# Graph network on one core: node work inside the summing loops, comparisons in halves, scatter index on ScalarE

**Profiler page.** How to read it: one execution, slowest core, us unless ns; L and a number is a source line. 1 busy time by engine, 2 the same in 40 slices (tenths; PEclk the granted TensorE clock), 3 DMA queues, 4 the chain that set the end, 5 groups by cost and what they waited for, 6 DMA issues and landing times.

```text
span 8561.6 us, 188480 instructions
## 1 busy us (share of the span) xinstructions
PE 5394.5 (63%) x61437; PEld 4722.7 (55%) x61821; DVE 5189.3 (61%) x10145; ACT 2710.1 (32%) x6903; POOL 4289.9 (50%) x3602
## 2 busy tenths in 40 slices
PE   4666555555555555555655552001599998899994
PEld 4654444444444444444444431000499998799994
DVE  8997777777777777777777745997411112311115
ACT  0135555555555555555555531000100000000000
POOL 3447877777788787877777874002211110011110
PEclk5566777777767777777777755555599998799997
DMA  2124444444444444444444433564299997599995
GB/s 72 38 65 134 134 134 134 134 135 134 134 127 126 135 134 134 134 133 135 134 133 131 125 95 103 243 254 176 102 389 388 387 389 267 203 389 389 388 389 179
DMA packets 1172866, 1618.50 MB, mean 189 GB/s; under 512 B 967948, under 2 KB 1066067, under 8 KB 1071638
## 3 DMA queue, kind: packets, MB, share of 16 engines
q1 hardware_dynamic: 1051958, 1434.00, 47.0%
q0 software_dynamic: 116944, 78.84, 3.6%
q10 hardware_dynamic: 3600, 102.40, 3.0%
HBM read 1048.50 MB, written 567.95 MB: 189 GB/s over the span
## 4 chain that ended last, share of the span: by engine, by line
PE 31%; issue 21%; POOL 20%; DVE 15%; DMA 8%; ACT 3%; SPq 1%; DVEq 1%; ACTq 1%; POOLq 0%
PE ps L909 23%; POOL by_src L547 19%; DVE arena L1202 7%; DMA by_src<-arena,rank 4%; DMA arena<-comb 3%; DVE arena L1012 2%; PE ps L800 2%; ACT arena L630 1%; ACT arena L610 1%; PE ps L879 1%; PE ps L767 1%; PE ps L786 1%; PE ps L901 1%; PE ps L900 1%; PE ps L861 1%
## 5 line engine op out<-in xcount | busy, mean ns | idle before, releaser
L547 POOL DMA_INDIRECT by_src<-arena,rank x3125 | 3735.1, 1195 | 1001.7 <-issue 898.8
L909 PE MATMUL ps<-arena 128*128 128x192 bf16 x24108 | 2033.3, 246 | 30.2 <-DMA arena<-counts 30.2
L909 PEld LDWEIGHTS ps<-arena 128*128 128x128 bf16 x24108 | 2003.2, 99 | 31.5 <-issue 29.9
L1012 DVE TENSOR_TENSOR arena<-col,arena 128x2048 bf16<-128x2048 bf16 (+2 forms) x1376 | 1678.9, 1220 | 344.7 <-PE ps L800 332.6
L630 ACT CAST arena<-ps 128x784 bf16<-128x784 f32 x1968 | 1596.0, 816 | 200.6 <-PE ps L800 179.9
L786 PE MATMUL ps<-arena 128*128 128x98 bf16 x3125 | 758.2, 243 | 1294.7 <-ACT arena L610 1276.4
L800 PE MATMUL ps<-arena 128*128 128x98 bf16 x15744 | 1340.0, 242 | 0.0
L1012 DVE TENSOR_TENSOR arena<-col_hi,arena 128x1568 bf16<-128x1568 bf16 (+2 forms) x1376 | 1330.6, 967 | 0.0
L578 POOL DMA_INDIRECT summed<-arena,dst_to x246 | 244.7, 995 | 2148.8 <-DVE arena L1365 2118.4
L786 PEld LDWEIGHTS ps<-arena 128*128 128x128 bf16 x3125 | 338.5, 108 | 1657.1 <-ACT arena L610 1647.2
L1358 DVE TENSOR_REDUCE arena<-ps 128x64 f32<-128x192 f32 x246 | 88.0, 358 | 1768.3 <-PE ps L909 1768.3
(11 more groups left out here) (214 smaller groups left out, 5599.2 us busy)
## 6 DMA issues: line engine op xcount, KB each, us to landing
arena<-counts SPq DMA_DIRECT2D x492, 1568.0 KB, 10.3
counts<-arena SPq DMA_DIRECT2D x246, 1568.0 KB
running<-arena ACTq DMA_DIRECT2D x25, 4000.0 KB, 14.5
arena<-comb SPq DMA_DIRECT2D x781, 128.0 KB
arena<-by_src SPq DMA_DIRECT2D x25, 2062.5 KB, 16.5
by_src<-arena,rank POOLq DMA_INDIRECT x3125
arena<-in_edge_attr SPq DMA_DIRECT2D x781, 64.0 KB
arena<-dst_rows SPq DMA_DIRECT2D x246, 64.0 KB, 9.5
```

Of the source, the lines that this page charges most:

```text
L547: nc.gpsimd.indirect_dma_start(out=by_src, out_offset=bass.IndirectOffsetOnAxis(ap=rank[r][:, k:k + 1], axis=0), in_=rows[r][:, k, :], in_ ...
L909: mm = nc.tensor.matmul(ps_out[h], half[h][z][:, k, :], ys[q][:, z * HZ + k, :], start=(z == 0 and k == 0), stop=(z == 1 and k == HZ - 1))
L1012: op = V.tensor_tensor(o, columns[:, :, :].unsqueeze(1).to_broadcast([P, n, m, 2]), key(k).rearrange("p (k e) -> p k e", e=2).unsqueeze(2) ...
```

**Starting point.**

| what | us |
|---|---|
| median of 3 runs (lowest, highest) | 8545.4 (8538.09, 8547.08) |
| profiled execution, its span | 8563.4, 8561.6 |
| ranking stage: first to last start of a scatter | 553.7 to 5239.7 |
| last scatter of sums of the second layer starts | 8441.9 |
| first load of the last node stage issued | 8449.5 |
| TensorE, VectorE, GpSimd busy from 820 to 4900 | 2388.5, 3071.3, 3256.7 of 4080 |
| TensorE busy, granted clock from 7000 to 7400 | 336.2 of 400, 0.78 |
| TensorE busy, granted clock, DMA share from 7400 to 8400 | 1000.0 of 1000, 1.00, 1.00 |

**Computes.**

```python
seg_sum = segment_sum(edge_attr, src, N)                # 400000 edges -> 12500 nodes
seg_max = where(cnt > 0, segment_max(edge_attr, src, N), 0)
h = concat([seg_sum, seg_max, seg_sum / max(cnt, 1), u[batch]])
x = layernorm(x + relu(h @ W1 + b1) @ W2 + b2)
def gcn(x, W, b):                                       # norm = dis[s] * dis[d], self loops added
    return segment_sum((x @ W)[s] * norm[:, None], d, N) + b
x = layernorm(x + gcn(relu(gcn(x, V1, c1)), V2, c2))
```

**Patch.** Five things. (1) The comparisons of the ranking stage (`rank_hots`, `tile_onehots`) are made in two instructions over half the tiles each instead of one. (2) The rank's last step goes from VectorE to ScalarE, two tiles into the next group. (3) The counters are renewed in four fp32 operations instead of five with integers. (4) The low keys have six buffers instead of two and are loaded ahead of the wait for the scatters; the count matmuls are spread evenly over the tiles; the count stores are issued by ScalarE. (5) In both layers a node step is done every seventh block, as soon as its nodes' sums have landed (first after block 32 of 123); only the last step stands behind the loop. The addition of `c2` to `xs` is made ahead of the second layer.

```diff
-            def hots(to, n, key):
+            def hots(to, n, key, parts=1):
+                size = n // parts
                 for k, o, columns, m in ((0, to[0], col2, P), (1, to[1], col2_hi, W)):
-                    op = V.tensor_tensor(o, columns[:, :, :].unsqueeze(1).to_broadcast([P, n, m, 2]),
...
+                    for z in range(parts):
+                        op = V.tensor_tensor(o[:, z * size:(z + 1) * size],
+                                             columns[:, :, :].unsqueeze(1).to_broadcast([P, size, m, 2]),
...
-                tile_hots(s, c).then_inc(b_hot, 1)
+                tile_hots(s, c, 2).then_inc(b_hot, 1)
...
-                V.tensor_scalar(rank[r][:, 0:n], best[:, 0:n], -MARK / LOW, float(LOW), ALU.add, ALU.mult).then_inc(b_pos, 1)
+            def rank_out(s, r):
+                n = members(s, r)
+                act.wait_ge(b_picked, s * RT + (r + 1))
+                nc.scalar.activation(rank[r][:, 0:n], best[r % 2][:, 0:n], ACT.Identity, scale=float(LOW),
+                                     bias=less_mark[:, 0:1]).then_inc(b_pos, 1)
...
-                V.tensor_copy(local_i[:, :], ps_local).then_inc(b_step, 1)
-                V.tensor_scalar(low_i[:, :], local_i[:, :], LOW - 1, None, ALU.bitwise_and).then_inc(b_step, 1)
-                V.tensor_scalar(carried[:, :], local_i[:, :], 8, None, ALU.logical_shift_right).then_inc(b_step, 1)
-                V.tensor_copy(low[1 - c][:, :], low_i[:, :])
-                V.tensor_tensor(high[1 - c][:, :], high[c][:, :], carried[:, :], ALU.add).then_inc(b_seed, 1)
+                V.scalar_tensor_tensor(both[:, :], ps_local, 1.0 / LOW, high[c][:, :], ALU.mult, ALU.add).then_inc(b_step, 1)
+                V.tensor_scalar(whole_up[:, :], both[:, :], -0.5 + 0.5 / LOW, WHOLE, ALU.add, ALU.add).then_inc(b_step, 1)
+                V.tensor_scalar(high[1 - c][:, :], whole_up[:, :], -WHOLE, None, ALU.add)
+                V.scalar_tensor_tensor(low[1 - c][:, :], whole_up[:, :], -WHOLE, both[:, :], ALU.add,
+                                       ALU.subtract).then_inc(b_seed, 1)
...
+        def blocks_with_nodes(eng, step, piece):
+            def seven(s, e, i):
+                for j in range(SW):
+                    step(s * SW + (LAG + j), (e + j) % 2)
+                    piece(j, s, e, i)
+            paired(eng, LAG, lambda b, h, i: step(b, h))
+            paired(eng, LATE, seven)
...
+                def nodes_in(j, s, e, i):            # SyncE
+                    if j == 2:
+                        for h in range(2):
+                            n = (LAG + SW * e + 1 - h) // 2
+                            sp.wait_ge(r_put[h], (s - e) * (8 * SW) + 16 * (q * B_HALF[h] + n))
+                            sp.sem_inc(r_seen, 1)
+                        load(s, e, i)
+                    if j == 4 and q and not (isinstance(s, int) and s == 0):
+                        result_store(s - 1, 1 - e, i)
+                blocks_with_nodes(sp, lambda b, h: counts_in(q, b, h), nodes_in)
...
+                    if j == 3:                        # TensorE, first layer alone
+                        turn_features(s, e)
+                    if j == 4:
+                        hidden(s)
+                    if j == 5:
+                        outputs(s)
...
+                    if j == 2:                        # VectorE
+                        features(s, e, i)
+                    if j == 6:
+                        result(s, e, i)
```

More of the change, by code:

```diff
@@ L56 @@
 JUNITS = BLOCKS * JS
-AFTER = [(j + 1) * ST // JS - (1 if (j + 1) * ST % JS == 0 else 0) for j in range(JS)]
+LAG = BLOCKS - (STEPS - 1) * SW
+LATE = STEPS - 1
+AFTER = [-(-(j + 1) * ST // JS) - 1 for j in range(JS)]
 LOW = 256
 MARK = 2.0 ** 20
+WHOLE = 2.0 ** 23
 HZ = W // 2
@@ L66 @@
 assert LOW - 1 + P * (FIRST[1] - 1) <= 2048 and (SUPER - 1) * ST + FIRST[1] >= COLS and SUPER > BLOCKS
+assert LAG % 2 == 0 and P * LAG >= COLS - 1 + SW * P and LATE % 2
 assert MARK / LOW > 2 * (E + 1) / LOW + P
@@ L149, in build @@
         mask_f = sb("mask_f", [P, P])
+        ident_low = sb("ident_low", [P, P], BF16)
         zeros_b = sb("zeros_b", [P, P], BF16)
@@ L205, in build @@
                   area(28288 + 2 * PAIRS * P, 2 * PAIRS, W, 2, dt=BF16)]
[L206 to L210, removed]
+        lo_row = areas(at, RT, 256, GT, P, dt=BF16)
+        at += RT * 256
+        lot = areas(at, 2, 256, GT, P, dt=BF16)
+        same = areas(at + 512, 2, 256, GT, P, dt=BF16)
+        snap = areas(at + 1024, 2, W // 2, W, dt=F16)
+        at += 1024 + W
         rows = areas(at, RT, GT * ROW, GT, ROW)
         at += RT * GT * ROW
+        both, whole_up = areas(at, 2, W, W)
+        at += 2 * W
         assert at <= BIGW
@@ L241, in build @@
         rank = [sb(f"rank{r}", [P, GT], I32) for r in range(RT)]
-        best = sb("best", [P, GT])
+        best = pair("best", [P, GT])
+        less_mark = sb("less_mark", [P, 1])
         local_i = sb("local_i", [P, W], I32)
@@ L330, in build @@
             "b_looked", "b_ranked", "b_picked", "b_pos", "b_rows", "b_seen"))
-        b_low = [sem(f"b_low{h}") for h in range(2)]
+        b_low = [sem(f"b_low{r}") for r in range(RT)]
         b_attr = [sem(f"b_attr{r}") for r in range(RT)]
@@ L348, in build @@
         r_row = [sem(f"r_row{h}") for h in range(2)]
-        r_half, r_built, r_added, r_run, r_kept = (sem(n) for n in (
-            "r_half", "r_built", "r_added", "r_run", "r_kept"))
+        r_half, r_built, r_added, r_run, r_kept, r_seen = (sem(n) for n in (
+            "r_half", "r_built", "r_added", "r_run", "r_kept", "r_seen"))
         r_put = [sem(f"r_put{h}") for h in range(2)]
@@ L406, in edges_in @@
                 for r in range(RT):
-                    n, h = members(s, r), r % 2
+                    n = members(s, r)
                     if not n:
                         break
+                    if not (isinstance(s, int) and s == 0):
+                        sp.wait_ge(b_lot, s * RT + (r + 1 - RT))
+                    sp.dma_start(lo_row[r][:, 0:n, :], comb[bass.ds(s * ST + r * GT, n), 0:P].unsqueeze(0).to_broadcast(
+                        [P, n, P])).then_inc(b_low[r], 16)
                     if not (isinstance(s, int) and s == 0):
@@ L413, in edges_in @@
                     sp.dma_start(rows[r][:, 0:n, 0:A], tile_rows[:, bass.ds(s * ST + r * GT, n), :]).then_inc(b_attr[r], 16)
[L414 to L427, removed]
             paired(sp, BLOCKS, edges_in)
@@ L476, in result_store, with counts_in, layer @@
                         :, bass.ds(g * SW, SW), :], res[h][:, :, :]).then_inc(m_store[h], 16)
-            def counts_in(q):
-                def load(b, h, i):
-                    if not at_start(b):
[L481 to L488, removed]
+            def counts_in(q, b, h):
+                if not at_start(b):
+                    sp.wait_ge(r_built, b + (q * BLOCKS - 1))
+                sp.dma_start(dst_row[h], dst_rows[bass.ds(b, 1), :].to_broadcast([P, P])).then_inc(r_row[h], 16)
+                for z in range(2):
+                    if not at_start(b):
+                        sp.wait_ge(r_half, b * 2 + (2 * q * BLOCKS - 3 + z))
+                    sp.dma_start(half[h][z].rearrange("p k i -> p (k i)"),
+                                 counts[z][bass.ds(b * P, P), :]).then_inc(r_in[h][z], 16)
+            def layer(q):
+                load = node_load(q + 1)
+                def nodes_in(j, s, e, i):
[8 more added lines that the diff above has]
+                blocks_with_nodes(sp, lambda b, h: counts_in(q, b, h), nodes_in)
+                for h in range(2):
+                    sp.wait_ge(r_put[h], 16 * (q + 1) * B_HALF[h])
+                load(LATE, 1, LATE // 2)
+                if q:
+                    result_store(LATE - 1, 0, LATE // 2)
+                    result_store(LATE, 1, LATE // 2)
             sp.wait_ge(k_scat, 16)
@@ L495, in _ @@
                 sp.wait_ge(m_done, (q + 1) * STEPS)
[L496 to L511, removed]
+                layer(q)
             for h in range(2):
@@ L633, in counts_kept, with counts_out @@
                         "p k (e w) -> p w k e", w=W)).then_inc(j_evac, 1)
+            def counts_out(b, h):
+                act.wait_ge(j_evac, b * JS + JS)
+                for z in range(2):
+                    act.dma_start(counts[z][bass.ds(b * P, P), :],
+                                  hist_s[h][:, z * HZ:(z + 1) * HZ, :].rearrange("p w i -> p (w i)")).then_inc(j_out[h], 16)
+            def rank_out(s, r):
+                n = members(s, r)
+                act.wait_ge(b_picked, s * RT + (r + 1))
+                nc.scalar.activation(rank[r][:, 0:n], best[r % 2][:, 0:n], ACT.Identity, scale=float(LOW),
+                                     bias=less_mark[:, 0:1]).then_inc(b_pos, 1)
             def tiles(s, e, i):
@@ L640, in tiles @@
                     snapshot(s, k)
+                    if k % GT == 2:
+                        if k > GT:
```

(118 more changed lines are left out.)

23 lines of the change are left out of this document (11 added, 12 removed).

**Effect.** Faster: a run takes 4.8% less time than it did.

The change takes 8143.4 us (median of 4 runs, 8120.8 to 8155.8) against 8546.2 us for the kernel before beside it: ratio 0.9524, 95% interval 0.9499 to 0.9549. The profiled execution took 8120.8 us, span 8119.0 us; it is the fastest of the four, so the two traces lie 443 us apart and the medians 403 us.

The account below looks back on a forecast made before the run. GpSimd's scatters were taken to bound the ranking stage (4634 of 4687 us). 8545 less 250 (halved comparisons) less about 120 (layers: 174 - 35 - 55 + 92 - 55) gave 8175 us, range 7980 to 8360.

Parts of the forecast that it names:

- the mechanism of the forecast: Ranking stage: scatters beside VectorE's 1.2 us comparisons end late; half as long comparisons should shorten such waits, 250 us less.
- a third of the 730 us lost: Ranking stage: 0.23 us times 3125 scatters, about 730 us, is lost beside comparisons; a third taken as gain, 250 us.
- the other changes of the ranking stage give almost nothing: Ranking stage: moved rank, fewer counter steps, earlier low keys and spread count matmuls relieve engines that are not the bound.
- The gap between the layers: First node stage: of the 174 us gap, about 35 us stay, for the last window's chain and first count load.
- The last node stage: End of the kernel, 8449.5 to 8561.6 us: shrinks to about 20 us, entered as 92 us in the sum.
- The node matmuls in the loop: Layers: node matmuls between TensorE's blocks cost about 4 us a step at full clock, 55 us in all.
- The forecast charged 55 us, 2 us a step: Layers: SyncE's queue waits for a landed store before each node load, so count loads start late; about 55 us.
- The way to the other side: Whole kernel: strongest slower case, longer scatter holds plus a starved TensorE, about 8700 us; slower given chance 0.03.
- The short comparisons holding scatters as long in total: Ranking stage, slower case: halves hold scatters as long in total and add their fixed cost, 50 us more.
- TensorE starving by 12 us a step: Layers, slower case: late count loads starve TensorE by 12 us a step over 27 steps, 325 us.

Follow-up runs that it names:

- thirds and quarters: Changed kernel with the rank comparisons in three parts and those of the counts in four, instead of two each: 8586.5 us (one run).

**Why the forecast was right, and which of its terms were off.**

The forecast was 8175 us: 250 us off the ranking stage and 120 us off the layers. Measured were 8143.4 us, with 365 us off the ranking stage and 73 us off the layers (traces). That the total came within 32 us is in part luck: the two misses, 115 us too little and 47 us too much, have opposite signs, and part of what the ranking stage gave (104 and 165 us in two pairs of runs) hangs on pauses of ScalarE that the forecast does not have.

**Main cause.** 365 of the 443 us between the two traces come from GpSimd's 3125 scatters, which went from 1195 to 1078 ns on average while the rest of GpSimd's time stayed. Scatters that began while VectorE compared were held to about the end of that comparison; with half as long comparisons each held one lost 0.32 instead of 0.58 us. With the comparisons made whole again in the changed kernel the mean scatter is 1189 ns, the stage is back within 20 us of before, and the kernel takes 8467.5 us. That is the mechanism of the forecast; its size, a third of the 730 us lost, should have been a half.

**The step that failed: the other changes of the ranking stage give almost nothing.** By themselves that is right (20 us). But with the comparisons halved alone in the kernel before, the time was 8478.9 us, 72 us less than the kernel before beside it: scatters of 1105 ns, and 415 us of waiting for ranks. The forecast took GpSimd for the bound whatever the halves gave; it was the bound for less than that. What made room was the rank's move to ScalarE with the cheaper counters: put back on VectorE in the changed kernel they cost 295 us (8438.8 us). Of these, 165 us are no matter of VectorE: an idle instruction on ScalarE in the rank's place brings them back (8273.6 us), and with it a pause of 12 to 14 us is gone that ScalarE made each time its loop jumped back. The remaining 130 us go with scatters of 1130 instead of 1078 ns. There 57% of the scatters are held (41% in the changed kernel, 1000 to 3000 us) and VectorE is busy 3005.8 instead of 2947.7 us (1000 to 4600 us); that the one makes the other is not shown. In the kernel before, the idle instruction with the halves is worth 104 us (8374.5 against 8478.9 us). Spreading the count matmuls is worth 60 us (8203.2 us without). The early load of the low keys and the count stores by ScalarE were not tried alone. So the kernel owes a good part of its gain to whether ScalarE pauses as its loop jumps back, which the forecast could not know from the diff, though unexplained idle time of up to 5.8 us a turn stood in the trace before. Why more instructions in the loop end the pause stays open.

**The gap between the layers**: 174 us, of which 35 were to stay; 33.8 us stayed. **The last node stage**: from 121.0 to 20.2 us, 92 us forecast (from its first load), 100.8 us measured (from the last running sum). **The node matmuls in the loop**: 4 us a step forecast, 4.4 us measured at full clock (granted clock 1.00 from 6890 to 6946 us), 57 us for 13 steps.

**The term that was not in the sum: TensorE's own pauses.** The forecast charged 55 us, 2 us a step, because SyncE's queue waits for landed sums before each node load and so starts count loads late. Beside the node matmuls the layers became 111 us longer: 69.9 us in the second, 98.3 less 57 us in the first. Of these, waits for counts are 48 us (78.5 against 30.2 us), 1.9 us for each of 26 steps in the loops: the term was of the right size. Another 35 us are eight pauses of TensorE of 3.6 to 5.0 us, one each time the loop of 14 blocks jumps back, each with one packet of instructions. The last 27 us or so are longer busy time of TensorE; its cause stays open. Whether the hold by SyncE or the traffic of the small transfers makes the counts late is not shown either: with the wait and the node loads moved to ScalarE the layers became 145 us longer still, as node loads then took 17 to 23 us beside full queues.

**The way to the other side** named two parts. The short comparisons holding scatters as long in total did not happen with halves; with thirds and quarters it did (1224 ns, 8586.5 us in a single run). TensorE starving by 12 us a step did not happen (1.9 us).

**What to carry to other kernels.**

When one engine is held up by another's instructions, shorter instructions help only as far as its suppliers have slack, so try the pieces together before calling one worthless; and shorter is not always better, as a run of very short ones can hold it longer than one long one (3.6 against at most 2.0 us here). Idle time of an engine that recurs once per loop turn with no releaser is worth comparing with the counts of the instruction queues: a few instructions more or less in the loop moved 104 and 165 us here, and unrolling a loop to 14 blocks brought TensorE 35 us of such pauses. A small load that others wait for landed sooner here where the large loads were kept from the queues ahead of it (3 against 20 us; the two kernels also issue it from different engines).

**What the runs showed of the hardware.**

- A scatter is held by comparisons that read two inputs from SBUF, to about the end of the running one as a rule (102 of 102 delayed scatters began inside one); with comparisons of 0.35 and 0.42 us (means) 11% of the scatters took 2.1 us or more, up to 3.6 us, with VectorE's instructions, most of them comparisons, back to back for all that time (149 of 149).
- ScalarE stops for 5 to 6 us (medians) a loop turn in two kernels and for 12.6 us in a third, and never for more than 2.1 us in the seven others. The three have 330 to 339 packets on one instruction queue, six of the seven 36 to 44; the seventh, with thirds and quarters, has 340, and there VectorE stops instead, for 4.1 to 5.3 us a turn. Adding one unused instruction per four tiles moved a kernel from the first kind to the second, twice.
- TensorE stops 3.6 to 5.0 us each time its loop of 14 blocks jumps back (eight times, 35.2 us), with one 16 KB packet of instructions beginning in each stop.
- A node load of 224 KB landed in 3.1 us (median of 14) behind held-back count loads, and the work behind it could go on 17 to 23 us after its issue where loads of 1.6 MB were queued.
